# Graph attention kernel: one-hot matrices built two groups ahead, scores converted part by part, 16 more row buffers

**Profile.** How to read it: one execution, slowest core, us unless ns; L and a number is a source line. 1 busy time by engine, 2 the same in 40 slices (tenths; PEclk the granted TensorE clock), 3 DMA queues, 4 the chain that set the end, 5 groups by cost and what they waited for, 6 DMA issues and landing times.

```text
span 1238.9 us, 14219 instructions
## 1 busy us (share of the span) xinstructions
PE 1092.8 (88%) x3709; PEld 521.3 (42%) x3709; DVE 856.8 (69%) x1489; ACT 330.8 (27%) x539; POOL 631.8 (51%) x580
## 2 busy tenths in 40 slices
PE   4998589999999999999998899967888988969981
PEld 2565454444444444444443344423433434444420
DVE  4822579999999999999757465566667663167765
ACT  1266630011002101100168333310111112043434
POOL 0022344444888887882047770057677675035770
PEclk9999679999999999999999999989999999868996
DMA  8566401111111011100130233257777776244774
GB/s 260 202 221 220 160 18 27 26 34 26 26 32 38 26 26 26 35 27 26 47 106 4 68 113 114 110 155 223 232 240 238 214 240 202 81 139 145 208 210 151
DMA packets 74832, 145.42 MB, mean 117 GB/s; under 512 B 27575, under 2 KB 28804, under 8 KB 72230
## 3 DMA queue, kind: packets, MB, share of 16 engines
q1 hardware_dynamic: 38150, 77.43, 18.4%
q0 software_dynamic: 29408, 63.08, 17.8%
q10 hardware_dynamic: 7232, 4.40, 1.3%
HBM read 127.52 MB, written 17.33 MB: 117 GB/s over the span
## 4 chain that ended last, share of the span: by engine, by line
PE 83%; DVE 7%; ACT 4%; issue 3%; POOL 1%; DMA 1%; SPq 0%; ACTq 0%; DVEq 0%; POOLq 0%
PE ps L697 36%; PE ps L777 12%; PE ps L754 9%; PE ps L900 7%; PE ps L628 5%; PE ps L825 3%; PE ps L705 2%; PE ps L737 2%; DVE arena L1430 1%; PE ps L630 1%; ACT arena L942 1%; PE ps L644 1%; PE ps L888 1%; DVE adjT L1448 1%; POOL arena L569 1%
## 5 line engine op out<-in xcount | busy, mean ns | idle before, releaser
L697 PE MATMUL ps<-arena 128*128 128x512 f32 x1024 | 441.7, 594 | 1.6 <-DVE arena L1298 1.6
L1298 DVE SCALAR_TENSOR_TENSOR arena<-arena,q_col,adjT 128x512 f32<-128x512 f32 x512 | 372.5, 749 | 39.0 <-PE ps L697 4.0
L697 PEld LDWEIGHTS ps<-arena 128*128 128x128 f32 x1024 | 195.2, 191 | 247.6 <-issue 159.5
L538 POOL DMA_INDIRECT t_dram<-eid,tidx x80 | 91.2, 1140 | 210.3 <-DMA t_dram<-eid,tidx 148.4
L777 PE MATMUL ps<-U,adjT 128*128 128x512 bf16 x512 | 162.8, 402 | 1.3 <-ACT adjT L1129 1.3
L569 POOL DMA_INDIRECT arena<-k_dram,srt x94 | 100.9, 1074 | 108.7 <-DMA k_dram<-arena 63.6
L554 POOL DMA_INDIRECT s_dram<-pay,addr x80 | 86.0, 1075 | 91.5 <-DVE addr L1352 67.4
L547 POOL DMA_INDIRECT ef<-in_adj,fn_i x80 | 106.2, 1327 | 25.9 <-issue 25.9
L754 PE MATMUL ps<-WT,arena 128*128 128x512 f32 x256 | 114.3, 600 | 3.1 <-ACT arena L1076 3.1
L544 POOL DMA_INDIRECT t_got<-t_dram,tidx x80 | 104.0, 1300 | 25.7 <-issue 24.1
L777 PE MATMUL ps<-arena,adjT 128*128 128x512 bf16 x256 | 102.0, 398 | 0.0
(11 more groups left out here) (286 smaller groups left out, 1194.3 us busy)
## 6 DMA issues: line engine op xcount, KB each, us to landing
arena<-in_adj SPq DMA_DIRECT2D x16, 1024.0 KB, 5.2
arena<-q_dram SPq DMA_DIRECT2D x43, 256.0 KB, 3.8
arena<-r_dram SPq DMA_DIRECT2D x32, 256.0 KB, 3.2
adjT<-f_dram SPq DMA_DIRECT2D x4, 1280.0 KB, 7.9
arena<-in_x SPq DMA_DIRECT2D x16, 256.0 KB, 3.0
den<-rden_dram ACTq DMA_DIRECT2D x32, 128.0 KB, 3.0
U<-in_x SPq DMA_DIRECT2D x2, 2048.0 KB, 9.4
x_dram<-arena SPq DMA_DIRECT2D x16, 256.0 KB, 2.1
```

The lines of the kernel that those rows point to most:

```text
L538: nc.gpsimd.indirect_dma_start(out=t_dram, out_offset=bass.IndirectOffsetOnAxis(ap=tidx[:, t:t + 1], axis=0), in_=eid[:, t:t + 1], in_offs ...
L697: mm(ps[:, 2 * v + u, :], Us[u][:, j, :], Pw[j % NP_BUF], start=(j == 0), stop=(j == NT - 1)).then_inc(P_free, 1)
L1298: v.scalar_tensor_tensor(out=Pw[j % NP_BUF], in0=r_b[u], scalar=q_col[:, j, ds(hp * 2 + u, 1)], in1=adjT[:, j, ds(b * BLK, BLK)], op0=ALU.max,
```

**Timings so far.**

- time, median of 3 runs: 1244.21 us (1239.99 to 1244.53)
- the profiled execution: its own time, its span: 1240.68 us, 1238.9 us
- TensorE busy: 1092.8 us (88%)
- VectorE busy: 856.8 us (69%)
- GpSimd busy: 631.8 us (51%)
- ScalarE busy: 330.8 us (27%)

**Reference program.**

```python
x = _layernorm(x + _L0_gnn_ref(x, adj, ...))             # dense graph attention and a small MLP
def _L1_gnn_ref(inst_feature, aggregator_matrix, rel_pair_index, Wq, bq, Wk, bk):
    q = (inst_feature[sub] @ Wq.T + bq).reshape(-1, HEADS, DK)      # 8 heads of 64
    k = (inst_feature[obj] @ Wk.T + bk).reshape(-1, HEADS, DK)
    att = ((q * k).sum(-1) / np.sqrt(DK)).T
    scores = zeros((HEADS, n, n)).at[:, sub, obj].set(att)
    scores = where(mask, -inf, scores)                   # mask: no edge in the adjacency matrix
    scores = scores.at[:, di, di].set(1e-07)
    attn = softmax(scores, axis=2)
    return (attn.sum(axis=0) / HEADS) @ inst_feature
x = _layernorm(x + _L1_gnn_ref(x, adj, pairs, Wq, bq, Wk, bk))
```

**Patch.**

1. Two one-hot matrices are built ahead of the loop, and group c builds that of group c + 2 instead of c + 1.
2. For each of the two parts of the edges the subtraction of the limit is followed at once by the conversion of its exponentials into three bf16 parts; before, both subtractions came first. The product that zeroes the bank of the segment sums stands earlier in TensorE's program, ahead of the limits.
3. The 16 tiles of x1 (`xs`) become row buffers 26 to 41 of the last stage. Each may be gathered into once VectorE has used it in the residual, and they are waited for in fours.
4. Two counters of VectorE's own steps are folded into the common one.

```diff
--- before.py
+++ after.py
@@ -239,9 +239,13 @@
                   + q_node + k_rows + q_rows + prod
                   + [arena[:, 11776 + 512 * u:12288 + 512 * u] for u in range(8)]
                   + [tab[:, 512 * u:512 * u + 512] for u in range(3)]
-                  + [tab[:, 3264:3776]])
-        FREE_NOW, FREE_SCORES, FREE_NEIGHBOURS, FREE_PARTS = 2, 14, 22, 25
+                  + [tab[:, 3264:3776]] + [xs[:, i, :] for i in range(NT)])
+        FREE_NOW, FREE_SCORES, FREE_NEIGHBOURS, FREE_PARTS, FREE_X1 = 2, 14, 22, 25, 26
         XR = len(x_rows)
+
+        def landing(slot):
+
+            return (slot // 2, 2) if slot < FREE_X1 else (FREE_X1 // 2 + (slot - FREE_X1) // 4, 4)
 
         def r_place(k):
 
@@ -306,7 +310,6 @@
         den_ready = sem("den_ready")
         rden_ready = sem("rden_ready")
         att_ev = sem("att_ev")
-        b4_added = sem("b4_added")
         den_out, den_in, rden_out, rden_in = sem("den_out"), sem("den_in"), sem("rden_out"), sem("rden_in")
         neg_ready = sem("neg_ready")
         exp_ready = sem("exp_ready")
@@ -343,7 +346,7 @@
         rows_used = sem("rows_used")
         sq_done, norm_done = sem("sq_done"), sem("norm_done")
         bound_dve, bound_pe, bound_act = sem("bound_dve"), sem("bound_pe"), sem("bound_act")
-        scaled, e1_arg = sem("scaled"), sem("e1_arg")
+        e1_arg = sem("e1_arg")
         e1_ready = sem("e1_ready")
         ob_ready, obT_ps, obT_sb = sem("ob_ready"), sem("obT_ps"), sem("obT_sb")
         e1_ps = sem("e1_ps")
@@ -353,7 +356,7 @@
         p_arg, p_exp, p_ready, r_scaled = sem("p_arg"), sem("p_exp"), sem("p_ready"), sem("r_scaled")
         v_ready = sem("v_ready")
         W_ready = sem("W_ready")
-        row_in = [sem(f"row_in{u}") for u in range(XR // 2)]
+        row_in = [sem(f"row_in{u}") for u in range(FREE_X1 // 2 + NT // 4)]
         fin_ps = sem("fin_ps")
         added = sem("added")
         o_nb, o_norm, o_last = sem("o_nb"), sem("o_norm"), sem("o_last")
@@ -587,11 +590,13 @@
                     pool.wait_ge(p_ready, 2)
                 if t == FREE_PARTS:
                     pool.wait_ge(stat_pe, 3)
+                if FREE_X1 <= t < XR:
+                    pool.wait_ge(added, t - FREE_X1 + 1)
                 if t >= XR:
                     pool.wait_ge(fin_ps, t - XR + 1)
                 nc.gpsimd.indirect_dma_start(
                     out=x_rows[t % XR], out_offset=None, in_=x1_dram,
-                    in_offset=bass.IndirectOffsetOnAxis(ap=srt[:, t, 1:2], axis=0)).then_inc(row_in[t % XR // 2], 16)
+                    in_offset=bass.IndirectOffsetOnAxis(ap=srt[:, t, 1:2], axis=0)).then_inc(row_in[landing(t % XR)[0]], 16)
 
         @block.tensor
         def _(pe):
@@ -845,6 +850,8 @@
             step = sums(1)
             guard_sums(CHUNKS - 1)
 
+            pe.wait_ge(stat_dve, 1)
+            mm(ps[:, 4, :], zero[:, :], zero[:, :].unsqueeze(1).broadcast_to([P, 4, P]), start=True, stop=False, skip_group_check=True)
             pe.wait_ge(stat_dve, 2)
             pe.wait_ge(obT_sb, CHUNKS)
             ks_next = node_tiles(0)
@@ -861,7 +868,6 @@
                 if c in FILL_LIMITS:
                     step = sums(1)
 
-            mm(ps[:, 4, :], zero[:, :], zero[:, :].unsqueeze(1).broadcast_to([P, 4, P]), start=True, stop=False, skip_group_check=True)
             for c in range(CHUNKS):
                 if c % 8 == 0:
                     pe.wait_ge(p_ready, c // 8 + 1)
@@ -893,8 +899,9 @@
             pe.wait_ge(v_ready, CHUNKS // 2)
             for t in range(ST):
                 pe.wait_ge(W_ready, t + 1)
-                if t % 2 == 0:
-                    pe.wait_ge(row_in[t % XR // 2], 32 * (t // XR + 1))
+                place, rows = landing(t % XR)
+                if place != landing((t - 1) % XR)[0]:
+                    pe.wait_ge(row_in[place], 16 * (rows * (t // XR) + min(rows, ST - t)))
                 if t >= 8:
                     pe.wait_ge(added, NT + t - 7)
                 mm(ps[:, t % 8, :], W[t % WR], x_rows[t % XR], start=True, stop=True).then_inc(fin_ps, 1)
@@ -1362,9 +1369,8 @@
             for half, landed in enumerate((x_res_in, x_late_in)):
                 part = slice(half * NT // 2, (half + 1) * NT // 2)
                 dve.wait_ge(landed, 16)
-                v.tensor_tensor(xs[:, part, :], xs[:, part, :], b4_row[:, :].unsqueeze(1).broadcast_to([P, NT // 2, F]),
-                                ALU.add).then_inc(b4_added, 1)
-                dve.wait_ge(b4_added, half + 1)
+                own_step(v.tensor_tensor(xs[:, part, :], xs[:, part, :],
+                                         b4_row[:, :].unsqueeze(1).broadcast_to([P, NT // 2, F]), ALU.add))
                 for t in range(half * NT // 2, (half + 1) * NT // 2):
                     dve.wait_ge(z4_ps, t + 1)
                     v.tensor_tensor(xs[:, t, :], ps[:, 6 + t % 2, :], xs[:, t, :], ALU.add).then_inc(y_ready, 1)
@@ -1449,18 +1455,18 @@
                     dve.wait_ge(prod_ready, t + 1)
                     v.tensor_reduce(att[:, t, :], prod[t % 2].rearrange("p (h d) -> p h d", h=H), AX.X,
                                     ALU.add).then_inc(rows_used, 1)
-                    if t % CH == 3 and c + 1 < CHUNKS:
-                        one_hot(c + 1)
+                    if t % CH == 3 and c + 2 < CHUNKS:
+                        one_hot(c + 2)
                 dve.wait_ge(rows_used, done)
-                v.scalar_tensor_tensor(out=att[:, c * CH:c * CH + CH, :], in0=att[:, c * CH:c * CH + CH, :],
-                                       scalar=1.0 / float(DH) ** 0.5,
-                                       in1=live_s[:, c * CH:c * CH + CH].unsqueeze(2).broadcast_to([P, CH, H]),
-                                       op0=ALU.mult, op1=ALU.mult).then_inc(scaled, 1)
-                dve.wait_ge(scaled, c + 1)
+                own_step(v.scalar_tensor_tensor(out=att[:, c * CH:c * CH + CH, :], in0=att[:, c * CH:c * CH + CH, :],
+                                                scalar=1.0 / float(DH) ** 0.5,
+                                                in1=live_s[:, c * CH:c * CH + CH].unsqueeze(2).broadcast_to([P, CH, H]),
+                                                op0=ALU.mult, op1=ALU.mult))
                 v.tensor_scalar(e1[:, c * CH * H:(c + 1) * CH * H], att_f[:, c * CH * H:(c + 1) * CH * H], 0.0, None,
                                 ALU.max).then_inc(e1_arg, 1)
 
             one_hot(0)
+            one_hot(1)
             own_step(v.tensor_tensor(k_ge, biota[:, 0:SP_].unsqueeze(2).broadcast_to([P, SP_, NT]),
                                      tend.unsqueeze(1).broadcast_to([P, SP_, NT]), ALU.is_ge))
             own_step(v.tensor_reduce(kt_f, k_ge, AX.X, ALU.add))
@@ -1492,7 +1498,6 @@
                 dve.wait_ge(stat_pe, q + 1)
                 v.tensor_tensor(m_e[:, lo_t * H:hi_t * H], att_f[:, lo_t * H:hi_t * H], ps[:, 6 + q, 0:(hi_t - lo_t) * H],
                                 ALU.subtract).then_inc(p_arg, 1)
-            for q, (lo_t, hi_t) in enumerate(((0, 64), (64, ST))):
                 p3, r3 = p9[:, lo_t:hi_t, 0:H], m_e.rearrange("p (t h) -> p t h", h=H)[:, lo_t:hi_t, :]
                 parts = [p25[:, lo_t:hi_t, k * H:(k + 1) * H] for k in range(3)]
                 dve.wait_ge(p_exp, q + 1)
```

**Predicted.** Three stretches were each bounded by a different engine: TensorE's one-hot wait in the score loop, its wait for the converted part, GpSimd's gathers at the last stage's end. 11 + 3 + 8 = 22 us from 1244.2: 1222 us, 8 in 10 between 1212 and 1234.

**Effect.** Faster: a run takes 2.8% less time than it did.

| | before | changed |
|---|---|---|
| time, median | 1242.1 us (1238.06 to 1244.53) | 1206.39 us (1206.14 to 1206.58) |
| ratio | | 0.9716, 95% interval 0.9685 to 0.9746 |
| span of the profiled execution | 1238.9 us | 1204.5 us |

A forecast was written before the change was run, and what follows sets the result against it.

The forecast's parts named there:

- What the forecast feared: Score loop keeps its pace, gathers landing late and TensorE's clock low; last stage stalls: about 1246 us; slower given 0.02.
- the 12 us for GpSimd's waits in the loop: Score loop: gain counted until GpSimd becomes the limit, from nine waits on VectorE of 18.2 us, 15.5 above usual gaps.
- the wrong engine: End of last stage: with sixteen more buffers GpSimd goes on gathering and TensorE sets the end, 8 us gained.
- Score loop: forecast 11 us: Score loop: building one-hot matrices two groups ahead removes TensorE's wait; 12 us less 1.2 us, about 11 us gained.
- The step that the loop passes to GpSimd's pace: Score loop: GpSimd becomes the limit, with twelve gathers a group at about 1.26 us, 15.1 us, plus stretched issues.
- 1.2 us for the second matrix ahead of the loop: Before the first score: the second one-hot matrix is now built there, costing 1.2 us of the loop's gain.
- the undisturbed 17.3 us: Score loop: about 17.3 us for each undisturbed group of the twelve.
- Parts of the exponentials: forecast 3 us: Before the segment sums: first part is converted before TensorE gets there, removing its wait from 1063.6 to 1067.6 us; 3 us.
- Last stage: forecast 8 us: Last stage: sixteen more buffers let GpSimd go on gathering; end near 1204.5 instead of 1212.0 us, counted as 8 us.
- The 0.90 us per tile: Last stage: pace of the first 70 tiles, 63.12 us; at it 94 tiles end at about 1204.5 us.
- The zero product: Moved product that zeroes the segment sums' bank: claimed to fall into an existing pause, with no gain of its own.

**Why the prediction was right on the loop's mechanism and too small by 14 us.**

The main cause of the gain is the one-hot matrix built two groups ahead. With that edit alone the kernel took 1218.8 us against 1238.5 us, and the score loop 203.3 us in place of 225.0 us. Before, TensorE stood 2.7 us in every undisturbed group for a matrix that VectorE built only behind a score tile, which itself waited for TensorE. With the wait gone the loop runs at the pace of GpSimd's gathers, 1.26 us each: leaving 11 gathers out shortens the loop by 13.3 us after the change, and by 3.0 us before it. What the forecast feared, that TensorE's short pauses would hold its clock low, did not come: ten groups of the loop had a mean granted clock of 0.98 after the change and 0.95 before it (1.00 is full speed).

Three steps of the forecast failed: the 12 us for GpSimd's waits in the loop was too small, the slow matmuls behind a pause were put at nothing, and the wrong engine was named for the end of the last stage.

- **Score loop: forecast 11 us, measured 21.9 us.** The step that the loop passes to GpSimd's pace was right; its size is what failed. The forecast added up GpSimd's visible waits in a cut of the loop (872 to 1020 us), 15.5 us, rounded that down to 12 us without a row that asked for it, and took off 1.2 us for the second matrix ahead of the loop. The time from GpSimd's first gather of k rows to its last fell by 18.6 us (216.15 to 197.51 us): the 15.5 us, 2.5 us of two more waits ahead of the cut, and the rest in shorter issues. Another 3.3 us lay behind its last gather: 8.8 us to the last score before, 5.6 us after, as the scores no longer wait there for TensorE's spreads. The mean group would have said nearly as much ahead of the change: ten whole groups took 183.5 us, 18.35 us each, while twelve gathers at 1.26 us and the 1.25 us by which an undisturbed group's issues were stretched are 16.4 us. Ten times the difference is about 20 us, and about 19 us less the second matrix. The forecast named only the undisturbed 17.3 us, but five of the ten groups took 18.7 to 20.6 us, each with TensorE at a lower clock behind its wait. Of the second matrix the trace shows 1.1 us at the first score, as forecast.
- **Parts of the exponentials: forecast 3 us, measured 6.8 us.** The pause was sized rightly at 3 us: before, the first segment product started 3.0 us after the last of the limits, 1.1 us of it with the zero product (the forecast read its start as 1067.6 us, a microsecond too late). Left out was what follows a pause: the first step of neighbour sums behind it took 5.1 us for 12 matmuls, 0.43 us each, where the others take 2.6 us, 0.22 us each. That is the 1.2 GHz level in place of 2.4 GHz, and the granted clock from the end of the limits to the end of the segment sums was 0.88 before and 1.00 after. The page "TensorE: Matmul & The Clock Gate" of the Trainium skill says in "What's actually happening" that TensorE falls to 1.2 GHz when idle and returns to 2.4 GHz under work; both levels are in the trace. With this part undone in the changed kernel, the pause and the slow step came back and the stage took 50.9 us in place of 44.1 us. The whole kernel took 1210.1 us in place of 1206.4 us, so the median time shows 3.7 of the 6.8 us; other stretches of the profiled execution were 1.7 us shorter.
- **Last stage: forecast 8 us, measured 6.0 us.** GpSimd did get ahead, and TensorE's last product starts 82.8 us after its first in place of 92.6 us. But the forecast named TensorE as the engine that then sets the end, and that step failed. The 0.90 us per tile that it read is TensorE's own 0.86 us with the slow first products averaged in; after its first product TensorE waits for nothing in the changed kernel. VectorE's adds start 0.89 us apart, 0.69 us of work and 0.20 us in which each waits for the add before it, since two tiles in a row may go to the same node tile. So they fall behind: the last add starts 0.8 us after the last product's start before the change, and 4.5 us after it now. TensorE's 9.8 us less these 3.7 us are the 6 us. That the wait of 0.20 us is what the adds lack was read from the trace, and wasn't tried.
- **The zero product** fell into a pause, as forecast. The coefficients kept their 27.8 us.

The first step of neighbour sums behind the pause, and steps of the loop behind TensorE's wait at full and at lower clock (start us, us, 12 matmuls each), all in the kernel before:

```profile
922.95 2.59 PE ps L777 x12
...
940.27 4.28 PE ps L777 x12
...
1068.32 5.12 PE ps L777 x12
```

The timeline of the last adds in the changed kernel, when TensorE's finished products lie waiting for them:

```profile
1173.23 0.69 DVE L1575 TENSOR_TENSOR adjT<-ps,adjT 128x512 f32 x1 [0.20 <-DVE adjT L1575]
1174.12 0.69 DVE L1575 TENSOR_TENSOR adjT<-ps,adjT 128x512 f32 x1 [0.20 <-DVE adjT L1575]
1175.01 0.69 DVE L1575 TENSOR_TENSOR adjT<-ps,adjT 128x512 f32 x1 [0.20 <-DVE adjT L1575]
```

No run separates how much of the loop's gain is the lower clock behind TensorE's waits, but the trace of the kernel before adds it up. Ten groups took 22.9 us less after the change. Of these, 12.6 us are ten times the 1.26 us between an undisturbed group (17.32 us) and the mean group after the change (16.06 us). In the five longer groups TensorE was busy for 15.9 to 16.3 us in place of 14.6 us, at a mean granted clock of 0.91 to 0.92 in place of 1.00; that is 7.7 us. The waits for the matrix in the first two of them, 4.7 and 3.3 us in place of 2.7 us, make up the rest, 2.5 us.

**What to carry to other kernels.**

When a wait is taken away and another engine becomes the limit, subtract that engine's work per round (number of instructions times their spacing) from the mean time of all rounds as measured, the slow ones included: about 19 us of the 21.9 us here. Its visible waits are a fair measure too, if they are added up over the whole loop and not rounded: 15.5 us in the window and 2.5 us ahead of it, where the forecast counted 12 us. A pause of TensorE can cost the pause and then slow matmuls behind it: here a pause of 3 us was worth almost 7 us in its stage. And before an engine is named as the next limit of a stage, each engine's spacing per tile is to be laid side by side: 0.86 us of TensorE and 0.89 us of VectorE decided the end of the last stage.

**What the runs showed of the hardware that was not expected.**

A gather's issue on GpSimd that begins while VectorE builds a one-hot matrix is held up to a fixed time behind it. Before the change a matrix ran from 921.06 to 922.28 us, and the gather that began at 921.30 us took 1.80 us in place of 0.95 us, to 923.10 us. After the change the matrix of 931.14 us ended at 932.35 us, and the gather that began at 931.57 us took 1.61 us, to 933.18 us. Both end 0.82 to 0.83 us behind the matrix, whenever they began. VectorE's score products hold it up in the same way when both their inputs lie in SBUF, and not when one is a spread in PSUM, as two gathers of the kernel before show:

```profile
893.19 0.68 DVE L1448 TENSOR_TENSOR adjT<-arena 128x512 f32<-128x512 f32 x1
893.55 1.16 POOL L569 DMA_INDIRECT arena<-k_dram,srt  x1 [1.32 <-DVE WT L1450]
...
902.41 0.69 DVE L1448 TENSOR_TENSOR adjT<-arena,ps 128x512 f32<-128x512 f32 x1 [0.72 <-PE ps L825]
902.72 0.95 POOL L576 DMA_INDIRECT arena<-q_dram,srt  x1 [0.30 <-issue]
```

In the traces of the kernel before and of the changed one, all 67 gathers that began with more than 0.15 us of a matrix or of a product from SBUF still to run ended 0.82 to 0.84 us behind it. All 32 that began during a product with a spread, and all 86 that began during a reduction of VectorE, took 0.95 to 0.96 us. The page "SBUF — State Buffer" of the Trainium skill says in "Who interferes with whom" that VectorE and GpSimd share one pair of ports under an exclusive lock; these issues agree with a block, not with a shared rate.
